# Packed weight transfers, maxima joined on TensorE, reciprocal roots on GpSimd, and twelve steps written out

**Profile.** How to read it: one execution, slowest core, us unless ns; L and a number is a source line. 1 busy time by engine, 2 the same in 40 slices (tenths; PEclk the granted TensorE clock), 3 DMA queues, 4 the chain that set the end, 5 groups by cost and what they waited for, 6 DMA issues and landing times.

```text
span 775.6 us, 22583 instructions
## 1 busy us (share of the span) xinstructions
PE 717.9 (93%) x6008; PEld 438.2 (56%) x6008; DVE 611.4 (79%) x1554; ACT 552.6 (71%) x1939; POOL 570.6 (74%) x805
## 2 busy tenths in 40 slices
PE   4749999999789999999966899999999999999997
PEld 3526777777567777777642444444444444444443
DVE  2768999999999999999975677777666666776753
ACT  2556999999889999999943565555555555555553
POOL 0417888787568778788733788888888888888886
PEclk8968999999999999999987999999999999999999
DMA  5622222222122222222208688889988888899883
GB/s 152 217 102 58 70 55 68 64 62 68 42 61 63 68 61 64 68 59 66 53 1 197 150 199 202 200 203 228 214 201 197 201 204 201 198 218 226 201 204 96
DMA packets 71558, 102.05 MB, mean 132 GB/s; under 512 B 18016, under 2 KB 54240, under 8 KB 71008
## 3 DMA queue, kind: packets, MB, share of 16 engines
q1 hardware_dynamic: 70512, 95.74, 51.0%
q10 hardware_dynamic: 1008, 5.85, 2.1%
HBM read 96.31 MB, written 5.24 MB: 131 GB/s over the span
## 4 chain that ended last, share of the span: by engine, by line
PE 58%; DVE 19%; ACT 9%; issue 7%; DMA 3%; SPq 1%; DVEq 1%; POOL 0%; ACTq 0%; POOLq 0%
PE ps L532 7%; PE ps L516 7%; PE ps L534 7%; PE ps L518 7%; PE ps L533 7%; PE ps L517 7%; ACT soft L618 5%; DVE negmax L846 3%; PE ps L438 3%; DVE sums L830 3%; PE ps L367 2%; DVE negmax L851 2%; PE ps L397 2%; PE ps L449 2%; PE ps L416 2%
## 5 line engine op out<-in xcount | busy, mean ns | idle before, releaser
L1140 POOL TENSOR_TENSOR hid_lo<-hid,hid_hi 128x512 f16<-128x512 f32 x256 | 293.1, 1161 | 77.3 <-ACT hid_hi L692 66.6
L692 ACT CAST hid_hi<-hid 128x512 f16<-128x512 f32 x256 | 156.6, 617 | 158.8 <-DVE hid L978 158.7
L978 DVE SCALAR_TENSOR_TENSOR hid<-ps,gates_wide 128x512 f32<-128x512 f32 x256 | 176.2, 689 | 109.9 <-PE ps L518 73.6
L618 ACT ACTIVATE soft<-ps,negmax 128x77 f32<-128x77 f32 x512 | 158.3, 336 | 7.8 <-DVE negmax L846 6.3
L1092 POOL TENSOR_TENSOR wmain<-soft,prob_g 128x512 f32<-128x512 f32 x64 | 76.1, 1189 | 76.4 <-ACT soft L618 69.7
L618 ACT ACTIVATION_READ_ACCUMULATOR soft<-ps,negmax 128x1 f32 x512 | 110.7, 216 | 0.0
L517 PE MATMUL ps<-x_lo,keys_hi 128*128 128x512 f16 x256 | 98.0, 383 | 0.0
L518 PE MATMUL ps<-x_hi,keys_lo 128*128 128x512 f16 x256 | 98.0, 383 | 0.0
L516 PE MATMUL ps<-x_hi,keys_hi 128*128 128x512 f16 x256 | 97.9, 383 | 0.0
L532 PE MATMUL ps<-hid_hi,values_hi 128*128 128x512 f16 x256 | 97.0, 379 | 0.8 <-POOL hid_lo L1140 0.8
L533 PE MATMUL ps<-hid_hi,values_lo 128*128 128x512 f16 x256 | 97.0, 379 | 0.0
(11 more groups left out here) (132 smaller groups left out, 1525.6 us busy)
## 6 DMA issues: line engine op xcount, KB each, us to landing
gates_wide<-gates_dram SPq DMA_DIRECT2D x256, 256.0 KB, 7.6
mask_in<-in_mask_BxSxS_ik SPq DMA_DIRECT2D x64, 128.0 KB, 2.1
ctxT<-in_ctx SPq DMA_DIRECT2D x64, 102.5 KB, 1.9
probT<-in_fsideT SPq DMA_DIRECT2D x64, 64.0 KB, 1.9
out<-keys_raw SPq DMA_DIRECT2D x16, 256.0 KB, 7.9
x_all<-in_x ACTq DMA_DIRECT2D x2, 1536.0 KB, 6.2
prob_g<-in_fside_BxSxS SPq DMA_DIRECT2D x64, 38.5 KB, 1.7
keys_raw<-in_L_ffn_keys ACTq DMA_DIRECT2D x1, 1024.0 KB, 4.9
```

Of the source, the lines that this page charges most:

```text
L618: v = act.activation(soft[:, p, h * KEYS:(h + 1) * KEYS], ps[:, bank_lg[r], (h - 4 * r) * KEYS:(h - 4 * r + 1) * KEYS], ACT.Exp, bias=negm ...
L692: act.copy(hid_hi[:, f % RING, :], hid[:, f % LAG, :]).then_inc(hhi_ready, 1)
L978: dve.scalar_tensor_tensor(hid[:, f % LAG, :], ps[:, bank_u[f % UP], :], 0.0, gates_wide[:, f, :], ALU.max, ALU.mult).then_inc(hid_ready, 1)
L1140: pool.tensor_tensor(hid_lo[:, f % RING, :], hid[:, f % LAG, :], hid_hi[:, f % RING, :], ALU.subtract).then_inc(hlo_ready, 1)
```

**Timings so far.**

- median of 3 runs: 778.94 us (778.55 to 784.25)
- the profiled execution: 777.51 us, span 775.6 us
- PE busy: 717.9 us (93%)
- DVE busy: 611.4 us (79%)
- ACT busy: 552.6 us (71%)
- POOL busy: 570.6 us (74%)
- chain that ended last, by engine: PE 58%, DVE 19%, ACT 9%, issue 7%, DMA 3%

**Reference program.**

```python
# x: 64 x 128 x 128 (batches x tokens x features), ctx: 64 x 77 x 128, f32 throughout
x = x + tanh(g_xattn) * attention(layernorm(x), ctx, ctx, fside, mask)   # 16 heads of 8
x = x + tanh(g_ffn) * experts(layernorm(x))                              # 32 experts of 64

# attention: softmax(q k^T / sqrt(8) + mask) * fside, times v, times wo, plus bias
# layernorm: (x - mean) / sqrt(var + 1e-5)
# experts: gates = sigmoid(x sel^T), only the 4 largest of 32 kept;
#          out = sum over experts of (relu(x keys_e) * gate_e) values_e
```

**Patch.** Weights and constants come in four packed arrays, made by the host: `w0` (identity, wq, wk, biases, gates, head mask), `w1` (the value and output weights), `eyes` (for the mask) and `late`. ScalarE issues most transfers at the start. The maxima over partitions, which GpSimd's `partition_all_reduce` of the columns of per-partition maxima made, become a product of a matrix of ones with these columns, so a sum over the partitions. The first parcel of reciprocal roots keeps ScalarE's square root; of the other four, GpSimd works out three and VectorE one, from an integer guess and three Newton steps. The parcels' borders change (`NORM_CUTS`), and steps 0 to 11 are written out. GpSimd's splitting runs from step 8 on, in the written-out steps 28 to 31 too, and its last two blocks follow behind step 63.

```diff
-X_CUTS = [0, 8, 16, 40, 64]
-EARLY = 40
+X_CUTS = [0, 4, 8, 16, 28, 44, 64]
+FILL = 3
-FIRST = 24
+FIRST = 20
+SHARE = 5
+NORM_CUTS = [0, 8, 16, 44, 84, 128]
...
-            peeled(-3, UNROLL)
-            looped(1, MID, early)
+            peeled(-3, FILL * UNROLL)
+            looped(FILL, MID, early)
...
         @block.sync
         def _(sp):
             sp.dma_start(x_all[:, 0:X_CUTS[1], :], x[:, 0:X_CUTS[1], :]).then_inc(x_in[0], 16)
-            for dst, src in ((ident, ident_c), (wq_sb, wq), (wk_sb, wk), (wv_sb, wv), (wo_sb, wo),
-                             (remmask, remmask_c), (headmask, headmask_c), (wv_st, wv_strips),
-                             (maskeye, maskeye_c), (maskeye_rem, maskeye_rem_c)):
-                sp.dma_start(dst[:], src).then_inc(weights_in, 16)
-            sp.dma_start(bias_q[:], column(bq)).then_inc(small_in, 16)
...
             load_ctx(0, 0)
             load_mask(0, 0)
+            sp.dma_start(eyes[:], eyes_in).then_inc(eyes_ld, 16)
...
         @block.tensor
-            warm(12)
-            pe.wait_ge(weights_in, 16 * 10)
+            warm(16)
+            pe.wait_ge(first_w, 16)
...
+                    if isinstance(t, int) and t == SHARE:
+                        pe.wait_ge(ones_ready, 1)
+                        pe.wait_ge(magn_ready, 3)
+                        pe.matmul(ps[:, bank_d, 3 * P:3 * P + 3], ones[:], magn[:], start=True, stop=True).then_inc(magn_shared, 1)
...
-                if t == -2:
-                    warm(4)
                 if t == -1:
                     warm(2)
                 if t == 0:
-                    warm(2)
+                    warm(4)
...
         @block.scalar
-            act.wait_ge(small_in, 16 * 8)
             load_x(1)
-            act.activation(gates_tanh[:], gates_in[:], ACT.Tanh).then_inc(tanh_done, 1)
-            act.activation(bias_qs[:], bias_q[:], ACT.Copy, scale=DH ** -0.5).then_inc(tanh_done, 1)
-            act.wait_ge(tanh_done, 2)
+            act.dma_start(w0[:], w0_in).then_inc(first_w, 16)
+            act.dma_start(w1[:], w1_in).then_inc(attn_w, 16)
+            load_x(2)
+            load_x(3)
+            act.dma_start(keys_raw[:], keys).then_inc(keys_in, 16)
+            act.dma_start(values_raw[:], values).then_inc(values_in, 16)
+            act.dma_start(late[:], late_w).then_inc(late_in, 16)
+            load_x(4)
+            load_x(5)
+            cut = slice(NORM_CUTS[0], NORM_CUTS[1])
+            act.wait_ge(var_ready[0], 7)
+            act.activation(norm_tmp[:, 5, cut], norm_tmp[:, 4, cut], ACT.Sqrt).then_inc(root_done, 1)
...
-                if t == 2:
-                    load_x(3)
-                    root(1, X_CUTS[1], EARLY)
...
+                if t == 4:
+                    act.wait_ge(norm_ready[1], 1)
+                if t == FILL * UNROLL - 1:
+                    act.wait_ge(norm_ready[2], 1)
...
-                if t == MID * UNROLL:
-                    root(4, EARLY, B)
-                    root(2, 0, FIRST)
                 if t == MID * UNROLL + 3:
-                    act.wait_ge(offset1_ready, 3)
+                    act.wait_ge(norm_ready[3], 1)
...
         @block.vector
+                if isinstance(t, int) and t == SHARE:
+                    dve.wait_ge(magn_shared, 1)
+                    dve.wait_ge(q_ready, t + 2)
+                    dve.tensor_scalar(magn_all[:], ps[:, bank_d, 3 * P:3 * P + 3], 1.0, None, ALU.mult).then_inc(magn_read, 1)
...
                 if t == 1:
-                    token_stats(24, 32)
                     dve.wait_ge(keys_in, 16)
-                    magnitude(0, keys_raw)
+                    magnitude(0, keys_raw[:])
                 if t == 2:
-                    token_stats(32, EARLY)
-                    dve.wait_ge(bn1_ready, EARLY)
-                    variance(1, bn1, mean1, X_CUTS[1], EARLY)
-                    dve.wait_ge(values_in, 16 * 2)
-                    magnitude(1, values_raw)
+                    dve.wait_ge(values_in, 16)
+                    dve.wait_ge(late_in, 16)
+                    magnitude(1, values_raw[:])
                     magnitude(2, selT)
...
+                if 3 <= t < 7:
+                    token_stats(28 + 4 * (t - 3), 32 + 4 * (t - 3))
+                if t == 6:
                     scales()
...
         @block.gpsimd
             pool.wait_ge(zeroed, 1)
-            pool.wait_ge(weights_in, 16 * 10)
-            pool.wait_ge(gated_w, 3)
+            pool.wait_ge(first_w, 16)
...
+            def spread_of(n):
+                cut, done = slice(NORM_CUTS[n], NORM_CUTS[n + 1]), norm_steps[n]
+                mean_sum, mean_diff, sq_sum, sq_diff, var_eps, half_var, sq_mean = (norm_tmp[:, k, cut] for k in (0, 1, 2, 3, 4, 5, 7))
+                me, qe, mo, qo = (bn_all[:, cut, k] for k in (1, 2, 4, 5))
+                pool.tensor_tensor(mean_sum, me, mo, ALU.add).then_inc(done, 1)
+                pool.tensor_tensor(mean_diff, me, mo, ALU.subtract).then_inc(done, 1)
+                pool.tensor_tensor(sq_sum, qe, qo, ALU.add).then_inc(done, 1)
+                pool.wait_ge(done, 1)
+                pool.tensor_scalar(mean_all[:, cut], mean_sum, -0.5, None, ALU.mult).then_inc(done, 1)
+                pool.wait_ge(done, 2)
+                pool.tensor_tensor(sq_diff, mean_diff, mean_diff, ALU.mult).then_inc(done, 1)
+                pool.wait_ge(done, 3)
+                pool.tensor_scalar(sq_mean, sq_sum, 1.0 / D, EPS, ALU.mult, ALU.add).then_inc(done, 1)
+                pool.wait_ge(done, 5)
+                pool.tensor_scalar(sq_diff, sq_diff, 0.25, None, ALU.mult).then_inc(done, 1)
+                pool.wait_ge(done, 7)
+                pool.tensor_tensor(var_eps, sq_mean, sq_diff, ALU.add).then_inc(done, 1)
+                pool.wait_ge(done, 8)
+                pool.tensor_scalar(half_var, var_eps, -0.5, None, ALU.mult).then_inc(done, 1)

+            def root_guess(n):
+                cut, done = slice(NORM_CUTS[n], NORM_CUTS[n + 1]), norm_steps[n]
+                pool.wait_ge(done, 9)
+                pool.tensor_scalar(norm_tmp[:, 6, cut].bitcast(I32), norm_tmp[:, 4, cut].bitcast(I32), -0.5, float(ROOT_SEED),
+                                   ALU.mult, ALU.add).then_inc(done, 1)
+            def root_better(n, k):
+                cut, done = slice(NORM_CUTS[n], NORM_CUTS[n + 1]), norm_steps[n]
+                half_var, y, z = (norm_tmp[:, k, cut] for k in (5, 6, 7))
+                pool.wait_ge(done, 10 + 4 * k)
+                pool.tensor_tensor(z, y, y, ALU.mult).then_inc(done, 1)
+                pool.wait_ge(done, 11 + 4 * k)
+                pool.tensor_tensor(z, z, half_var, ALU.mult).then_inc(done, 1)
+                pool.wait_ge(done, 12 + 4 * k)
+                pool.tensor_scalar(z, z, 1.5, None, ALU.add).then_inc(done, 1)
+                pool.wait_ge(done, 13 + 4 * k)
+                pool.tensor_tensor(rstd_all[:, cut] if k == 2 else y, y, z, ALU.mult).then_inc(done, 1)
+            def offsets(n):
+                cut = slice(NORM_CUTS[n], NORM_CUTS[n + 1])
+                pool.wait_ge(norm_steps[n], 22)
+                pool.tensor_tensor(offset_all[:, cut], mean_all[:, cut], rstd_all[:, cut], ALU.mult).then_inc(norm_ready[n], 1)

+            def normal_part(n, k):
+                if k == 0:
+                    spread_of(n)
+                if k == 1:
+                    root_guess(n)
+                    root_better(n, 0)
+                if k == 2:
+                    root_better(n, 1)
+                if k == 3:
+                    root_better(n, 2)
+                    offsets(n)
...
             def extra(t):
-                if t == 2:
-                    pool.wait_ge(magn_ready, 3)
-                    pool.partition_all_reduce(magn_all[:], magn[:], P, ABSMAX).then_inc(magn_shared, 1)
-                if t == 3:
+                if t == 0:
+                    pool.wait_ge(bn1_ready, NORM_CUTS[2])
+                if 0 <= t < 4:
+                    normal_part(1, t)
+                if t == 7:
+                    pool.wait_ge(bn1_ready, NORM_CUTS[3])
+                if 7 <= t < 11:
+                    normal_part(2, t - 7)
+                if t == 8:
                     pool.wait_ge(scale_ready, 1)
+                if t == MID * UNROLL:
+                    pool.wait_ge(bn1_ready, B)
+                    pool.wait_ge(bn2_ready, FIRST)
+                if MID * UNROLL <= t < (MID + 1) * UNROLL:
+                    normal_part(3, t - MID * UNROLL)
+                if 8 <= t < B:
+                    i = t // UNROLL - 2
+                    split_part(i, slice(i * P, (i + 1) * P), t % UNROLL)
+                if B <= t < B + 2:
+                    split_block(BLOCKS - 2 + t - B)
```

More of the change, by code:

```diff
@@ L214, in group, with steps @@
             return 0 <= i < GROUPS if isinstance(i, int) else True
-        def steps(eng, step, extra, early=lambda t: None):
+        def steps(eng, step, extra, early=lambda i, j: None, late=lambda i, j: None):
```

(124 more changed lines are left out.)

164 lines of the change are left out of this document (72 added, 92 removed).

**Effect.** The edit saved 3.3% of the run time.

The changed kernel takes 754.72 us (median of 4 runs, 753.76 to 756.56) against 779.29 us before: the ratio is 0.9674, with a 95% interval of 0.963 to 0.9719. The profiled execution of the kernel before spans 775.6 us, that of the changed one 752.7 us, so 22.9 us of span went. The kernel before took 778.6 to 779.7 us (medians) in the three sets of runs of this study, so differences of about 1 us between kernels are not read. The page of the changed kernel: span, busy time by engine, and slices of 18.8 us as before.

What follows compares the result with a forecast made beforehand. It took ScalarE to bound the full attention steps (5.29 us each) and TensorE the second half, both unchanged. Gains of 12 + 10 + 5 less 3 gave 24 us, so 755 us, range 746 to 764.

Steps and rivals of the forecast that it cites:

- The start: Ahead of step 0: packed weights land earlier, warming products behind them go; first exponential at 14.5 instead of 26.55, 12 us gained.
- Steps 0 to 6: Pipeline filling, 18.6 us lost: product with ones replaces GpSimd's shared maxima (about 7), table loads go; 10 us gained.
- Steps 6 to 28: In steps 7 to 10 GpSimd both works out roots and splits weights, which costs 3 us.
- Steps 28 to 31: Four steps around 200 us, 8.7 lost to statistics and root loads: GpSimd takes this over, 5 us gained.
- The second half: After the attention steps: bound by TensorE, stays as it is.
- The strongest way to slower: 6.5 MB queued delay first inputs, 23 chained GpSimd instructions per part stall steps: all lost, 788 us; slower 0.03.

**Why the prediction was right in its sum, and wrong in parts.**

The main cause of the measured gain lies in the first 54 us: of the 22.9 us of span that went, 23.1 were gained up to step 6 (a step is one turn of the attention pipeline, counted from its first exponential; that of step 6 comes at 53.75 instead of 76.90), and the later stretches cancel to about nothing (6.0 - 4.0 - 2.3). Two parts of the change are needed for it, as a run each shows. With the all-reduce put back on GpSimd the changed kernel takes 766.48 us instead of 754.72. With the weights in eighteen transfers on SyncE's queue again it takes 769.94. These losses, 11.8 and 15.2 us, are together more than the whole gain of 24.6, so they are no shares of it: in the kernel before, the product with ones in place of the all-reduce gained 4.3 alone. The time of 755 us was forecast closely, and yet hardly a term had its size. That the errors cancel was luck: with the terms as measured, the start was 1.9 us short, steps 0 to 6 were 3.0 over, and the rest was 2.3 short.

- **The start, 12 us forecast, 10.1 measured.** The step was right in its mechanism: the weights' transfers set the first exponential, and with them out of the way it moved from 26.55 to 16.41 us. The scale and offset of the first batches were ready at 8.7, as forecast; from there the estimate left 5.9 us to the first exponential, and it took 7.7. Most of this difference the forecast did not count: sixteen warming products now stand ahead of TensorE's first transposition, which came at 11.06 us. With twelve it came at 9.55, when the first normalized batch was there, but the exponential came at 16.40 all the same, since the granted clock of the first 16.4 us was 0.90 instead of 1.00. The last microsecond here matters little to the whole: in four traces with this order of loads the first exponential came anywhere from 15.20 to 16.41 us, and step 6 began at 53.62 to 53.92, because TensorE then waited for a context, until 19.6 to 20.3.
- **Steps 0 to 6, 10 us forecast, 13.0 measured.** Right in mechanism, low in size. The all-reduce was taken for 7 us of GpSimd, from its record to the next instruction; step 3, which had waited for it, became 9.3 us shorter. Put back where the maxima were ready, it held GpSimd for 13.75 us and the step for 13.15 more, because 5.89 us pass ahead of its record; in the kernel before these could hide behind a wait of 9.40 us for the maxima. (The execution that was traced took 2.2 us more than the median, so these sizes may be that much high.) Steps 1 and 2 became 5.5 us shorter together. The forecast had left VectorE its statistics there; 16 batches of them and the parcel's variance moved away, and in step 2 a pair of table loads went, as forecast. No run takes this part by itself. That the product's place matters as much as its cost (0.56 us) was not in the forecast: in the kernel before, with the product alone in step 3, ahead of a projection, 4.3 us were gained, since TensorE waited 8.05 us for the maxima there.
- **Steps 6 to 28, a loss of 3 us forecast because GpSimd splits weights and works out roots together, 4.0 measured.** The reason is wrong, and the size was luck. Where GpSimd does both, steps 8 to 10 take 5.28, 5.28 and 5.30 us, a full step's 5.29. Most of the loss, 2.8 us, is step 6, with 8.11 us: there VectorE works out the scales, nine instructions from 57.58 to 60.03, while ScalarE waits 2.25 us. Before the change the same instructions stood in step 3, behind the all-reduce, and ScalarE waited 0.74 us for VectorE there. They were not removed; it seems that they only lost their cover, but no run moved them.
- **Steps 28 to 31, 5 us forecast because GpSimd takes the work over, 6.0 measured.** The size was near and the reason mostly wrong. With the square root back on ScalarE and the rest on VectorE, in one parcel of 40 columns, this stretch takes 25.09 us against 23.80 with GpSimd and 29.83 before. So GpSimd and Newton are worth 1.3 of the 6.0. By difference about 4.7 go with one parcel in place of two, which no run shows by itself. Newton's steps on VectorE are worse than what they replace: 31.05 us, 762.77 in all.
- **The second half, no change forecast.** It holds within what executions differ by. Steps 32 to 59 take the same 149 us in both kernels. From step 60 to the end the kernel before took 402.6 us and another with the old second half 404.4; the changed one took 404.9, and the others with its second half 404.2 to 406.4. A loss of 1 or 2 us there is not excluded.
- **The strongest way to slower** was that 6.5 MB queued at once would delay the first steps' inputs, and that chained GpSimd instructions of 0.4 us each would stall every step they sit in. The delay is there but small: GpSimd waited 3.44 us for a mask at 24.38, and TensorE 1.92 us for a context. With the weights in eighteen transfers on SyncE's queue beside the same bulk it was large: issues took up to 2.29 us and the last weight was there at 23. The chained instructions start 0.28 to 0.39 us apart, near what was feared, but steps 8 to 10 hold them without a loss.

On a page that bears on this: the Trainium skill, GPSIMD Engine Reference, "4. When to use GPSIMD", names GpSimd as the only option for a reduction across partitions. The runs differ: for three columns a product with ones on TensorE takes 0.56 us, where GpSimd is held for 13.75. It gives a sum and not a maximum, which is enough here because the scales only need a bound.

What stays open: how much packing alone would give without starting the bulk loads at once; whether the eighteen transfers come late by their number or by their place behind SyncE's queue; what moving the statistics out of steps 1 and 2 gives; and what writing out twelve steps gives by itself, apart from the places it makes. None of these was tried.

**What to carry to other kernels.**

Cost an instruction by how long its queue is held when its inputs are ready, not from its record to the next: a wait ahead of it can hide as much again. When a long stall is taken out, look for short work that had been hidden in it (here, it seems, nine small instructions on VectorE, in a step that took 2.8 us more) and give that a place of its own. Place an operation that waits for another engine where its input is long ready, not merely where it is cheap, and join small parcels before moving them to another engine (by difference, that was worth 4.7 us here, the move 1.3).

**What was not expected of the hardware.**

- The all-reduce of 3 columns over 128 partitions, called once in the kernel, held GpSimd for 13.75 us in the trace: 5.89 ahead of its record, 0.39 recorded, 7.46 behind it.
- A VectorE product of 40 columns took 0.97 us while GpSimd ran a 1.19 us instruction, and 0.20 us alone. The Trainium skill, SBUF — State Buffer, "SBUF: two separate sides", says that VectorE, with two inputs in SBUF, and a GpSimd instruction that reads SBUF take one pair of ports in turn, each for a whole instruction; the trace agrees, VectorE's instruction ending at 195.03 and GpSimd's at 194.98.
- With the weights in eighteen transfers on SyncE's queue and the bulk loads in flight (400 GB/s from 10 to 20 us), one issue there took up to 2.29 us. In the kernel before it mostly took 0.43, and in the changed kernel about 0.5 at 404 to 419 GB/s.
- With sixteen warming products instead of twelve the granted clock of the first 16.4 us was 1.00 instead of 0.90, and the first exponential came at 16.41 us instead of 16.40. The sixteen themselves took 8.82 to 10.19 us in the five traces that have them; why is not shown.
